# A two-layer attention and expert kernel: steps of several operations moved, stacks loaded in whole pieces, weighed sums copied by ScalarE

## What was changed

The order of the parts in a stack is kept; its transfers go over all 128 partitions of `parts` at once instead of two halves of 64, for all stacks but the first batch's first group, which keeps its two halves and gets weights of its own (`wqk_first`). The loads of the small weights and of batches 3 to 7 are issued later, the batches one a turn. The early batches' rope sums, casts and splits, the list writes, the rows of the experts' input, the gather and cast of the lists, and the loads and tanhs of the experts' rows move to other steps. `copy_sums` moves from VectorE to ScalarE.

```diff
-STACK_IN = 4 * PARTS * 16
+STACK_IN = 2 * PARTS * 16
-XN_AT, QK_AT, GATE_AT, UP_AT, DOWN_AT = 0, (2, 4, 19, 23), (7, 24, 28), (13, 26, 33), 36
+XN_AT, QK_AT, GATE_AT, UP_AT, DOWN_AT = 0, (2, 4, 19, 23), (7, 24, 27), (13, 26, 33), 36
-FINISH_AT, STATS2_AT, RSTD2_AT, RMS_AT, NORM2_AT, ROWS_AT, WRITE_ROWS_AT = 18, 19, 20, 21, 25, 27, 35
+FINISH_AT, STATS2_AT, RSTD2_AT, RMS_AT, NORM2_AT, ROWS_AT, WRITE_ROWS_AT = 18, 19, 20, 21, 25, 32, 36
-CHOICE_STEPS, RANK_AT, PLACE_AT = (0, 1, 11, 12, 13, 14, 15, 16), 10, (15, 16, 17, 18)
+CHOICE_STEPS, RANK_AT, PLACE_AT = (0, 1, 11, 12, 13, 14, 15, 16), 10, (14, 16, 18, 21)
-SUM_AT, PART1B_AT, SPLIT_AT, STACK_AT = (11, 12), (13, 14), (13, 14), 17
+SUM_AT, PART1B_AT, SPLIT_AT, STACK_AT = (8, 10), (9, 11), (11, 16), 17
-TABLE_AT, LISTS_AT, FLOAT_AT, TURN_LISTS_AT, FETCH_FROM = 14, 20, 23, 25, 30
+TABLE_AT, LISTS_AT, FLOAT_AT, TURN_LISTS_AT, FETCH_FROM = 14, 18, 26, 27, 30
-Y_AT, Y_TANH_AT = 8, 10
+Y_AT, Y_TANH_AT = 11, 17
...
+        wqk_first = r_prep.take([D, 2, P])
...
             def stack1(b, g, which):
...
-                    for half in range(2):
-                        for r, part in enumerate(order):
-                            sp.dma_start(dst[FD * r:FD * r + FD, GH * g + 4 * half:GH * g + 4 * half + 4, :],
-                                         parts[64 * half:64 * half + 64, i, part, g, :]).then_inc(stack1_in[g].sem, 16)
+                    for r, part in enumerate(order):
+                        sp.dma_start(dst[FD * r:FD * r + FD, GH * g:GH * g + GH, :], parts[:, i, part, g, :])\
+                            .then_inc(stack1_in[g].sem, 16)
...
-                if t == 0 and step == 2:
+                if t == 0 and step == 10:
                     load_small()
-                    for b in range(3, B):
-                        load_x(b)
+                if step == 14 and 3 <= t + 3 < B:
+                    load_x(t + 3)
...
             # qk on TensorE
+                weights = wqk_first[:, i] if b == 0 and g == 0 else wqk[:, i, g]
+                pe.matmul(bank, weights, xnT[:, b % 2], start=True, stop=True).then_inc(made["qk"].sem, 1)
...
             # second_step on ScalarE; the same lines leave VectorE's second_step
+                for b, i in sums_at(t, step):
+                    copy_sums(b, i)
...
+            def copy_sums(b, i):
+                wait_for(act, pv_unit, b, UNITS.index((i, i)))
+                if b > 0 or i > 0:
+                    wait_for(act, made["o"], b, i - 1)
+                nc.scalar.copy(sums.rearrange("p h q -> p (h q)"), pv).then_inc(sums_done.sem, 1)
...
             # VectorE, ahead of the turns
+            for i in range(2):
+                nc.vector.tensor_scalar(wqk_first[:, i].rearrange("d (a f h) -> d a h f", a=2, h=4),
+                                        wqk_in[:, i, 0:P].rearrange("d (a h f) -> d a h f", a=2, f=FD),
+                                        factors[i], None, ALU.mult).then_inc(wqk_done, 1)
+            for i in range(2):
+                order_weights(i, 1)
             normalise(0)
+            for i in range(2):
+                order_weights(i, 0)
```

More of the change, by code:

```diff
@@ L608, in stacked @@
                 for half in range(2):
-                    eng.wait_ge(first_in[half], STACK_IN // 2)
+                    eng.wait_ge(first_in[half], STACK_IN)
         def prep_over(eng):
@@ L812, in scores1 @@
                 if slot == 0 and c < 2 and b == 0:
-                    pe.wait_ge(first_in[c], STACK_IN // 2)
+                    pe.wait_ge(first_in[c], STACK_IN)
                 elif slot == 0 and c % 2 == 0:
@@ L862, in qk @@
                         pe.wait_ge(wqk_done, 4)
-                pe.matmul(bank, wqk[:, i, g], xnT[:, b % 2], start=True, stop=True).then_inc(made["qk"].sem, 1)
+                    elif b == 1:
+                        pe.wait_ge(wqk_done, 6)
+                weights = wqk_first[:, i] if b == 0 and g == 0 else wqk[:, i, g]
+                pe.matmul(bank, weights, xnT[:, b % 2], start=True, stop=True).then_inc(made["qk"].sem, 1)
             def turn_weights():
@@ L1669, in minus2 @@
                     .then_inc(minus2_done.sem, 1)
[L1671 to L1675, removed]
             def divide(b, i):
@@ L1797, in second_step @@
                     tile_hid(k)
-                for b, i in sums_at(t, step):
-                    copy_sums(b, i)
             nc.vector.memset(minus_half[:], -0.5).then_inc(half_done, 1)
@@ L1804, in _, with order_weights @@
             dve.wait_ge(wqk_sem, 32)
[L1805 to L1809, removed]
+            factors = (Q_SCALE, 1.0)
+            def order_weights(i, g):
+                nc.vector.tensor_scalar(wqk[:, i, g].rearrange("d (f h) -> d h f", h=GH),
+                                        wqk_in[:, i, P * g:P * g + P].rearrange("d (h f) -> d h f", f=FD),
+                                        factors[i], None, ALU.mult).then_inc(wqk_done, 1)
+            for i in range(2):
+                nc.vector.tensor_scalar(wqk_first[:, i].rearrange("d (a f h) -> d a h f", a=2, h=4),
+                                        wqk_in[:, i, 0:P].rearrange("d (a h f) -> d a h f", a=2, f=FD),
+                                        factors[i], None, ALU.mult).then_inc(wqk_done, 1)
+            for i in range(2):
+                order_weights(i, 1)
             normalise(0)
+            for i in range(2):
+                order_weights(i, 0)
             dve.wait_ge(v_ones1_done, 1)
```

## What the kernel has to compute

```python
# layer 0: squared scores, 16 heads of 16 features, values of 8
A = einsum('bhcf,bhsf->bhcs', q * 16**-0.5, k)**2 * causal
o = (A @ v) / (A.sum(-1) + 1e-5);      s = o @ Wo
h = silu(x @ wg.T) * (x @ wu.T);       g = silu(h @ wd.T)
# layer 1: softmax attention, 16 heads of 8, 4 key heads, rope on q and k
q = rope(x @ Wqa @ Wqb);  k, v = split(x @ Wkva @ Wkvb);  k = rope(k)
s = softmax(q @ k.T * 8**-0.5 + causal) @ v @ Wout + bout
# layer 1: each token goes to the one of 8 experts with the highest score
xn = rmsnorm(x);  e = argmax(xn @ gate_w.T);  p = max(softmax(xn @ gate_w.T))
g = silu(p * (silu(xn @ W1[e] + b1[e]) @ W2[e] + b2[e]))
```

## Baseline

| | before |
|---|---|
| median of 3 runs | 888.83 us (880.32 to 895.56) |
| profiled execution: its own time, its span | 886.16 us, 884.4 us |
| mean granted TensorE clock, share of full speed | 0.917 |
| busy: PE, DVE, ACT, POOL | 87%, 63%, 52%, 54% |
| the chain that ended last: PE, POOL, issue, DVE, SPq, ACT, DMA | 43%, 20%, 12%, 9%, 6%, 5%, 3% |

### Its profile

One profiled execution on the slowest core, in us unless ns is written; L12 is line 12 of the kernel. 1 busy time (PEld: TensorE's weight loads), 2 busy tenths in 40 slices (PEclk: granted clock), 3 DMA queues, 4 the chain that ended last, 5 costly groups with the idle time before them and its releaser, 6 DMA issues.

```text
span 884.4 us, 16419 instructions
## 1 busy us (share of the span) xinstructions
PE 765.2 (87%) x5562; PEld 387.2 (44%) x5562; DVE 556.9 (63%) x1370; ACT 458.0 (52%) x919; POOL 481.2 (54%) x711
## 2 busy tenths in 40 slices
PE   4598898887989898869888799999999999899785
PEld 2234353443444444424444255555555556455311
DVE  4243746353464635335897688878888887778444
ACT  1455665564656566444014365556555555555573
POOL 3643647273565646473555555748557584363442
PEclk8798999998999999979856699999999999999955
DMA  3762125415262422240833132342432414322141
GB/s 88 117 159 96 59 74 59 86 58 72 72 82 75 66 91 72 85 41 17 233 46 45 55 73 83 108 116 108 112 122 91 121 71 115 130 78 105 38 120 37
DMA packets 76371, 76.85 MB, mean 87 GB/s; under 512 B 13353, under 2 KB 69026, under 8 KB 76288
## 3 DMA queue, kind: packets, MB, share of 16 engines
q1 hardware_dynamic: 71776, 70.76, 31.3%
q0 software_dynamic: 3552, 4.24, 1.9%
q10 hardware_dynamic: 960, 0.79, 0.8%
HBM read 13.37 MB, written 6.92 MB: 23 GB/s over the span
## 4 chain that ended last, share of the span: by engine, by line
PE 43%; POOL 20%; issue 12%; DVE 9%; SPq 6%; ACT 5%; DMA 3%; ACTq 1%; another core or an unknown queue 1%; POOLq 0%; DVEq 0%
PE ring_mr_pv L1073 7%; POOL squares_experts L1853 6%; PE av_er L1054 5%; PE av_er L838 4%; SPq L730 4%; POOL token_list L1898 3%; PE misc L876 3%; PE ring_mr_pv L1032 3%; PE misc L1114 3%; PE misc L1122 3%; DVE ffn_stack L1659 3%; POOL parts_rows L1842 3%; PE ring_mr_pv L822 3%; ACT q_stack_probs L1282 2%; PE ring_mr_pv L1028 2%
## 5 line engine op out<-in xcount | busy, mean ns | idle before, releaser
L1171 ACT ACTIVATE squares_experts<-ring_mr_pv 128x512 f32<-128x512 f32 x320 | 184.0, 603 | 163.0 <-PE ring_mr_pv L822 153.8
L1282 ACT ACTIVATE q_stack_probs<-av_er 128x512 f32<-128x512 f32 x320 | 175.2, 596 | 146.7 <-PE av_er L1054 144.2
L1659 DVE TENSOR_REDUCE ffn_stack<-ring_mr_pv 128x1 f32<-128x512 f32 (+3 forms) x352 | 206.2, 633 | 17.0 <-PE ring_mr_pv L1032 13.9
L1853 POOL TENSOR_SCALAR_AFFINE_SELECT squares_experts<-squares_experts 128x640 f32<-128x640 f32 (+2 forms) x192 | 87.0, 485 | 151.4 <-ACT squares_experts L1171 147.3
L1994 POOL TENSOR_SCALAR_AFFINE_SELECT q_stack_probs<-q_stack_probs 128x512 f32<-128x512 f32 x128 | 81.5, 657 | 95.0 <-ACT q_stack_probs L1282 94.4
L822 PE MATMUL ring_mr_pv<-q_stack_probs,k_stack_tiles 96*128 96x512 bf16 (+3 forms) x512 | 112.2, 309 | 9.5 <-DMA k_stack_tiles<-parts_rows 5.7
L1028 PE MATMUL ring_mr_pv<-mask,ident_b 64*128 64x128 bf16 (+2 forms) x704 | 110.5, 257 | 5.2 <-DVE ffn_stack L1659 4.8
L838 PE MATMUL av_er<-squares_experts,v_ones_stack 128*32 128x512 f32 (+3 forms) x1024 | 98.1, 456 | 19.5 <-POOL squares_experts L1853 19.5
L822 PEld LDWEIGHTS ring_mr_pv<-q_stack_probs,k_stack_tiles 96*128 96x128 bf16 x512 | 46.2, 102 | 88.4 <-issue 42.8
L1359 DVE TENSOR_TENSOR prep_project<-misc,parts_rows 128x512 f32<-128x512 f32 x32 | 22.1, 691 | 56.7 <-ACT parts_rows L1185 56.6
L876 PE MATMUL misc<-xnT_tanh,ffn_stack 128*128 128x512 f32 x96 | 54.4, 649 | 0.4 <-DVE prep_project L1359 0.4
(11 more groups left out here) (218 smaller groups left out, 1424.7 us busy)
## 6 DMA issues: line engine op xcount, KB each, us to landing
k_stack_tiles<-squares_experts SPq DMA_DIRECT2D x39, 578.0 KB
q_stack_probs<-parts_rows SPq DMA_DIRECT2D x192, 64.0 KB, 2.6
k_stack_tiles<-parts_rows SPq DMA_DIRECT2D x180, 64.0 KB, 2.6
prep_project<-prep_project SPq DMA_DIRECT2D x36, 64.0 KB
ffn_stack<-prep_project SPq DMA_DIRECT2D x36, 64.0 KB
x_all<-L_attn_hidden_states SPq DMA_DIRECT2D x8, 256.0 KB, 4.7
rows<-sg_tile_out SPq DMA_DIRECT2D x8, 256.0 KB, 3.0
squares_experts<-L_ffn_W SPq DMA_DIRECT2D x1, 2048.0 KB
```

The lines of the kernel that those rows point to most:

```text
L1171: nc.scalar.activation(squares[:, c % 2, slot], ring[:, n % RING], ACT.Square)\
L1282: nc.scalar.activation(probs[:, u % 2, group_at(n)].rearrange("p h q -> p (h q)"), er[:, n % ER], ACT.Exp, scale=EXP_SCALE).then_inc(exp_d ...
L1659: nc.vector.tensor_reduce(maxima[:, i, h0:h0 + heads], mr[:, (MB * b + n) % MR, 0:heads * keys].rearrange("p (h k) -> p h k", h=heads), AX ...
L1853: g.affine_select(out=view, in_=view, compare_op=ALU.is_ge, fill=0.0, base=0, pattern=pattern, channel_multiplier=-1).then_inc(masked1.sem, 1)
```

## Timing with the edit

Run time went down by 3.2%.

The changed kernel takes 859.05 us (853.43 to 861.82, 4 runs), the kernel before 889.55 us (880.32 to 895.56, 4 runs). The ratio is 0.9683, with a 95% interval of 0.9584 to 0.9781: 30.5 us off, faster by 2.2% to 4.2%. The profiled execution took 860.98 us with a span of 859.0 us, against a span of 884.4 us, so the two traces account for 25.4 us.

What follows compares the result with a forecast made beforehand. TensorE, 87% busy, was taken to bound the kernel nearly throughout, so only places where it stops can pay. Terms of 6 + 3 + 6 + 4 + 1 = 20 us off 888.8 gave 869 us, between 853 and 884.

Steps and rivals of the forecast that it cites:

- sum of 20 us: Whole kernel: 6 + 3 + 6 + 4 + 1 = 20 us off 888.8, giving 869 us.
- Tanhs, 8 us of stall less 2 given back: Last turn: tanhs from step 17 instead of 10 remove about 8 us of stall, some given back; counted 6 us.
- Lists, 3 us: At the lists: VectorE's cast waits for the gather at step 23; three steps later it waits less, 3 us off.
- First layer, 6 us: First layer: spreading list writes ahead of GpSimd's masks and splitting the ropes in two turns cuts TensorE's waits, 6 us.
- Copies of the sums on ScalarE, 4 of 22 us: Sums' copies of 0.70 us, 32 of them, leave VectorE for ScalarE; 4 of their 22 us reach the path.
- Whole stacks, 1 us: Stack transfers: whole stacks halve the issues, but the transfers have half a turn to land; 1 us off.
- The other side, 892 us: Strongest contrary case: ScalarE takes the sums' copies and crowded tanhs ahead of exponentials, loses all it gains; 892 us.

## Review

### Why the prediction was right, and where its sum was wrong

The direction, the range and the reason were right: TensorE bounds this kernel, and moves pay where it stands still. The main cause of the outcome is that five moves of steps (the list writes, the early ropes, the rows of the experts' input, the loads and the tanhs) took away waits of TensorE for GpSimd, SyncE and ScalarE. Put into the old kernel without the rest of the change they took 856.99 us against 890.85, a ratio of 0.9604 (0.9569 to 0.9640), no slower than the whole change with 0.9683 (0.9584 to 0.9781). The sum of 20 us was too small by a third. That it came so near is in part luck: its terms erred both ways, and the list writes, which it counted on, pay only with the move of the rows, which it does not name. A step is dated here by ScalarE's squares in the first layer and its exponentials in the second, one of which comes in each step. The terms:

- *Tanhs, 8 us of stall less 2 given back.* The mechanism was right, the 6 us a little small: with the loads and tanhs of the experts' rows alone put back the last turn took 44.6 us instead of 36.6, so 8.0 us, and the kernel 871.84 us. The 8 us of stall were misread, though. They were counted from 831.5 us, the end of an exponential in the chain of waits, but the chain shows an engine's work only where something later waited for it last. ScalarE's own timeline has more exponentials, up to 833.5 us, and then ScalarE stands idle for 5.53 us; in the changed kernel it is idle for 0.41 us before its first tanh (start us, us, line, operation, idle time before it and what ended it; before, then after):

```profile
832.40 1.09 ACT L1282 ACTIVATE q_stack_probs<-av_er 128x512 f32<-128x512 f32 x2
839.03 0.98 ACT L1325 ACTIVATE squares_experts<-v_ones_stack,score 128x128 f32<-128x128 f32 x3 [5.53 <-DMA v_ones_stack<-expert_out]
```

```profile
821.09 0.69 ACT L1336 ACTIVATE squares_experts<-v_ones_stack,score 128x128 f32<-128x128 f32 x2 [0.41 <-DMA v_ones_stack<-expert_out]
```

  The give-back, tanhs and exponentials crowded into fewer steps, is there: ScalarE is busy for 21.89 of 29.5 us before and 20.67 of 23 us after. The windows of the two traces (us, then busy us and count of PE, PEld, DVE, ACT and POOL, granted clock, share of the DMA engines, GB/s), before and then after:

```profile
840.50:870.00 29.50, 25.35 (x90) 4.86 (x90) 12.63 (x20) 21.89 (x56) 13.39 (x14) 0.50 0.35 97
```

```profile
821.00:844.00 23.00, 17.91 (x77) 3.95 (x76) 14.19 (x18) 20.67 (x55) 14.05 (x13) 0.70 0.51 141
```

  The forecast had no term for TensorE's clock: after the stall of the old kernel it was granted 0.50, the 1.2 GHz level, up to the end, and its 25.35 busy us were most of this stretch; the changed kernel was granted 0.70 there. How much of the 8.0 us is the clock, no run separates.
- *Lists, 3 us, because VectorE's cast waits less three steps later.* Wrong. The second layer's turn 0 took 54.7 us before and 55.6 after; over the ten kernels traced here (the two and eight variants of them) it took 52.0 to 54.7 us with the old steps of the lists and 50.5 to 55.6 us with the new. The cast was not the only one behind the list write of 11.4 to 11.7 us: GpSimd waits for it before its gather, and the four causal masks behind the gather, 2.40 us, then held TensorE for 2.9 us. TensorE's wait for the cast, 4.6 us, did go, but its waits for masks in this turn rose from 1.7 to 7.5 us; the other one, of 4.6 us, lies ahead of the last list write. The forecast moved one waiter and forgot the next in GpSimd's order. TensorE's waits in this turn (who, for whom: total us, times, longest us), before (460 to 516 us) and after (444 to 500 us):

```profile
PE misc L1102 <- DVE gate_route L1541: 4.6, 1, 4.6
PE ring_mr_pv L1073 <- POOL q_stack_probs L1994: 1.7, 1, 1.7
```

```profile
PE ring_mr_pv L1076 <- POOL q_stack_probs L2007: 7.5, 2, 4.6
```

- *First layer, 6 us, from list writes and splits ahead of the masks.* The mechanism was right, the size was not. GpSimd's masks stood behind the list writes and splits, and what came was 6.8 us at steps 20 to 25 of turns 2 to 6 and 6.0 us in turn 7, 12.8 together, less 2.2 us that came back on the way to the second layer, in step with the ropes' move. With the list writes and ropes alone put back, those steps took 5.8 us instead of 4.57 in turns 3 to 6 and 13.15 instead of 7.67 in turn 7, and the kernel 869.81 us. The waits that the forecast read ended at 340 us; the worst place, a gap of 7.1 us at 384.5 us, lay outside.
- *Not in the sum at all: the rows of the experts' input, moved from step 27 to 32.* They are what makes the list writes pay. A list write at step 21 delays the root mean squares behind it on GpSimd, the rows come late, and VectorE holds back a copy that TensorE needs. With the rows alone put back, the kernel took 876.18 us, with 12.9 us more at steps 30 to 35 of turns 3 to 6; the list writes moved without them, in the old kernel, gave 1.2 us a turn at one place and lost 1.5 to 3.8 us a turn at the other.
- *Copies of the sums on ScalarE, 4 of 22 us.* A little too large: with the copies alone put back on VectorE the tiles' turns 1 to 6 took 1.7 us more, and over the ten kernels traced 3.1 us more on average (309.1 to 312.5 us with VectorE's copies, 307.0 to 308.5 with ScalarE's). The Trainium skill's page "Perfetto Trace Analysis", section "Optimizing Scalar/DVE Operations", says that moving work from a saturated VectorE to ScalarE may make sense; here it gave about 3 us for 22 us moved, and the longest single wait of TensorE for VectorE in these turns of the old kernel was 1.4 us.
- *Whole stacks, 1 us.* Mis-sized and put to the wrong part. One start of a turn, turn 1, gained 4.9 us, but with the stacks alone put back into halves that stretch took the same 22.3 us and the kernel 853.55 us. The later loads account for it: the eight traces with them take 21.7 to 22.3 us there and the two without 27.2 and 25.3, though no run moves the loads alone. The same queue had issued the loads ahead of batch 1's stack, whose last piece was issued at 73.8 us while TensorE was out of work at 72.4. The windows of the kernel before show the gap and what followed it, and the changed kernel's the same time without it:

```profile
72.40:75.90 3.50, 0.06 (x2) 0.05 (x1) 1.04 (x2) 0.64 (x2) 1.94 (x6) 0.85 0.30 105
75.90:83.00 7.10, 7.10 (x27) 3.46 (x28) 1.31 (x7) 3.40 (x7) 0.00 (x0) 0.59 0.30 105
```

```profile
72.40:83.00 10.60, 10.09 (x75) 4.15 (x74) 5.58 (x17) 7.93 (x16) 5.90 (x13) 1.00 0.88 105
```

  TensorE did nothing for 3.5 us, and in the next 7.1 us, busy throughout, it got a mean clock of 0.59, most of it at 1.2 GHz: 29 matmuls in the 10.6 us, where the changed kernel did 75 with 1.00, the 2.4 GHz level. A gap of 3.5 us cost 4.9.
- *The other side, 892 us, if ScalarE took copies and tanhs ahead of exponentials.* It did not come: in the last turn ScalarE is nearly full, but it waits for a load only once, for 0.41 us.

### What to carry to other kernels

Where engines run fixed orders of work, price a move twice: by what no longer waits behind the moved operation at its old place, and by what now stands behind it at the new one; here the list writes paid only together with a later step for the rows that depend on what they delay. Look for the bounding engine's gaps over the whole span, the single turns at the joins of stages above all, and price each as its length plus what the half clock behind it costs. Read an engine's idle time from its own timeline; a chain of waits leaves out the work that nothing waited for last. In a fixed order a wait that is moved off one engine is only gone if no other engine waits for the same event in front of needed work.

### What the runs showed of the hardware

- VectorE's rows of the experts' input, four `tensor_scalar` of 128x128, took 1.10 us in the changed kernel with GpSimd idle (248.3 us), and 2.67 us with the list writes alone moved, beside GpSimd's cast of 0.62 us and subtraction of 1.25 us; single ones reached 1.82 us against a median of 0.34 us in the kernel before. The Trainium skill's page "SBUF — State Buffer", section "Who interferes with whom", says that VectorE's `tensor_scalar` can use a pair of ports shared with GpSimd, and that the one that comes first keeps the pair for its whole instruction. The trace agrees with that; no run here separates the port from another reason. The line of VectorE's timeline with the list writes alone moved (start us, us, line, operation, idle time before it and what ended it):

```profile
199.48 2.67 DVE L1452 TENSOR_SCALAR sg_tile_out<-x_all,mean_var,rms 128x128 f32<-128x128 f32 x4 [0.93 <-POOL rms L1879]
```

- Executions of the same work differ by stretches in which nothing is released. In the kernel before, no semaphore was updated from 202.8 to 209.1 us, neither by an engine nor by a transfer, and the waits of 90 to 340 us show it as a wait for something unknown:

```profile
ACT squares_experts L1171 <- remote: 5.6, 1, 5.6
```

  Such stretches, of 2 to 6 us, differ between the traces in number and length, but their place is not always chance: nine of the ten traces have one of 2.9 to 4.7 us at steps 25 to 30 of the first layer's turn 5, between 281 and 306 us. In five of these a 16 KB packet of the instruction queue took 4.9 to 8.0 us there, against a median of 1.1 to 1.2 us, and ended 0.5 to 1.3 us before the stretch did (in the changed kernel 281.1 to 288.2 us, the stretch 285.2 to 288.7 us); in the other four no packet of instructions took over 3 us there, and packets of 4.2 and 6.7 us near 151 us came without such a stretch (kernel before; list writes and early ropes taken back). Late instructions are thus a candidate and not shown; the cause is open. These stretches, and a spread of 15 us over the four times of the kernel before, are why single times that lie within some us of each other prove little here, and why the experiments were read by steps.
- The cost of issuing a transfer did not follow its size: 12 half pieces of 64 KB took 7.58 us of SyncE's queue in the kernel before (57.1 us), 6 whole pieces of 128 KB 3.82 us in the changed one (51.4 us), 0.63 and 0.64 us each. The next 12 half pieces took 9.05 us, so the cost is not constant either.
